# A graph and expert network: row list before counts, zero products in TensorE's waits, merge bases by ScalarE, shifts on GpSimd

**Trace summary.** One profiled execution on the slowest core, in us unless ns is written; L12 is line 12 of the kernel. 1 busy time (PEld: TensorE's weight loads), 2 busy tenths in 40 slices (PEclk: granted clock), 3 DMA queues, 4 the chain that ended last, 5 costly groups with the idle time before them and its releaser, 6 DMA issues.

```text
span 840.1 us, 14814 instructions
## 1 busy us (share of the span) xinstructions
PE 718.3 (86%) x5068; PEld 454.3 (54%) x5068; DVE 494.1 (59%) x1461; ACT 199.9 (24%) x365; POOL 205.6 (24%) x261
## 2 busy tenths in 40 slices
PE   2688999899888998886299995899999999799894
PEld 1455555555556785455255552688555455555441
DVE  6688998978889624986433332961233021350798
ACT  6112321111112131422010010433233121243123
POOL 3000000000005552421345532370000000130567
PEclk9999999999999989996599998799999999879798
DMA  8998999999995000213347764440700000500004
GB/s 334 361 409 337 370 359 364 373 345 364 372 346 212 2 1 1 103 73 139 119 120 251 251 223 141 184 200 9 295 0 1 0 1 0 202 3 1 0 1 122
DMA packets 29594, 146.78 MB, mean 175 GB/s; under 512 B 3946, under 2 KB 4322, under 8 KB 17613
## 3 DMA queue, kind: packets, MB, share of 16 engines
q1 hardware_dynamic: 25676, 133.21, 42.2%
q0 software_dynamic: 3840, 12.59, 4.0%
HBM read 131.30 MB, written 14.48 MB: 174 GB/s over the span
## 4 chain that ended last, share of the span: by engine, by line
PE 61%; DMA 16%; DVE 12%; POOL 4%; issue 4%; ACT 2%; POOLq 1%; DVEq 0%; SPq 0%; ACTq 0%
PE psum L1437 17%; DMA X<-in_edge_attr 12%; PE psum L1574 12%; PE psum L1490 7%; PE psum L1698 5%; PE psum L1709 5%; PE psum L1758 4%; PE psum L1479 3%; DVE psum L1349 3%; DMA spare<-in_edge_attr 2%; DVE ln_st L962 2%; PE psum L1495 2%; POOL ln_rs L660 1%; PE psum L1650 1%; PE psum L1688 1%
## 5 line engine op out<-in xcount | busy, mean ns | idle before, releaser
L660 POOL TENSOR_TENSOR ln_rs<-ln_ve,small 125x1 f32<-125x1 f32 x60 | 46.2, 770 | 185.2 <-DVE ln_ve L964 177.2
L1490 PE MATMUL psum<-X 128*32 128x128 f32 x1728 | 60.1, 281 | 30.7 <-DMA X<-in_edge_attr 22.3
L1027 DVE TENSOR_SCALAR spare<-U,X 128x200 bf16<-128x200 f32 x328 | 83.6, 318 | 0.0
L1490 PEld LDWEIGHTS psum<-X 128*32 128x32 f32 x1728 | 45.6, 111 | 51.2 <-DMA X<-in_edge_attr 35.6
L1574 PE MATMUL psum<-AT,hi 125*128 125x500 f32 (+1 forms) x240 | 57.4, 376 | 17.6 <-ACT hi L799 13.8
L1437 PE MATMUL psum<-HT,W 128*128 128x417 f32 (+1 forms) x192 | 67.3, 512 | 0.0
L791 ACT ACTIVATE X<-psum 128x128 f32<-128x128 f32 x81 | 22.4, 277 | 184.0 <-PE psum L1490 184.0
L1437 PE MATMUL psum<-HT,late 128*128 128x417 f32 (+1 forms) x144 | 56.1, 546 | 1.1 <-ACT HT L914 0.9
L1574 PEld LDWEIGHTS psum<-AT,hi 125*128 125x128 f32 x240 | 42.5, 203 | 25.9 <-ACT hi L799 14.6
L1022 DVE TENSOR_TENSOR spare<-U 128x500 bf16<-128x500 f32 x82 | 55.7, 679 | 0.3 <-issue 0.3
L1574 PE MATMUL psum<-AT,lo 125*128 125x500 f32 (+1 forms) x240 | 55.4, 369 | 0.0
(11 more groups left out here) (261 smaller groups left out, 1274.5 us busy)
## 6 DMA issues: line engine op xcount, KB each, us to landing
X<-in_edge_attr SPq DMA_DIRECT2D x54, 1024.0 KB, 6.9
spare<-in_edge_attr SPq DMA_DIRECT2D x27, 1024.0 KB, 7.0
picked_rows<-H SPq DMA_DIRECT2D x10, 512.0 KB, 2.7
U<-expert_rows SPq DMA_DIRECT2D x9, 512.0 KB, 7.1
W<-in_moe_w SPq DMA_DIRECT2D x8, 512.0 KB, 7.3
W<-in_w SPq DMA_DIRECT2D x2, 2048.0 KB, 10.7
late<-in_tv_w SPq DMA_DIRECT2D x1, 4096.0 KB, 14.8
W<-in_tv_w SPq DMA_DIRECT2D x1, 4096.0 KB, 12.5
```

Source lines behind the costliest of these rows:

```text
L660: pl.tensor_tensor(o, v, minus_half[0:v.shape[0], :], ALU.pow).then_inc(inv_std_ready, 1)
L1027: nc.vector.tensor_scalar(key_hot[s][:, j, :], iota_key, keys[s][:, j:j + 1], None, ALU.is_equal)
L1490: mm = nc.tensor.matmul(psum[s][HOT * f:HOT * (f + 1), 0:P], dst_hot[s][:, j, :], edge_rows[s][:, j * D + f * P:j * D + (f + 1) * P], star ...
```

**Old kernel.**

| What | Value |
|---|---|
| median of 3 runs (range) | 843.65 us (840.97 to 846.32) |
| profiled execution, its span | 841.87 us, 840.1 us |
| busy: PE, DVE, ACT, POOL | 86%, 59%, 24%, 24% of the span |
| chain that ended last: PE, DMA, DVE, POOL | 61%, 16%, 12%, 4% |
| mean granted clock of TensorE | 0.934 |
| granted clock, 520 to 540 us (PE busy 10.77 us) | 0.63 |
| granted clock, 540 to 560 us (PE busy 20.00 us, 103 products) | 1.00 |
| granted clock, 720 to 740 / 740 to 760 us | 0.74 / 0.84 |
| granted clock, 780 to 800 us | 0.74 |
| chain from 529.23 us: first 66 products of the second aggregation | 15.98 us |

**Task.**

```python
x = x + gnn0(layernorm(x), edge_attr, edge_index)      # messages, segment sum, update, gelu, norm
# mixture of experts, 2 of 8 per node
w, i = top_k(softmax(xn @ router_w.T), 2)
h = relu(einsum('lc,efc->lef', xn, w1_all) + b1_all)
x = x + sum_k(w_k * (einsum('lef,ecf->lec', h, w2_all) + b2_all)[i_k])
# second graph layer
agg = segment_sum(xn[src], dst);  h = (1 + eps) * xn + agg
h = relu(batch_norm(h @ W1 + b1)); h = relu(batch_norm(h @ W2 + b2));  x = x + xn + h
# merged feed-forward: gates, merged weights, residual norm
g = (relu(xn @ gfc1_w.T + gfc1_b) @ gfc2_w.T + gfc2_b).mean(nodes)
W1m = W1 + sum_e g[e] * tv_W1[e];   W2m = W2 + sum_e g[e] * tv_W2[e]
res = xn + relu(xn @ W1m.T + b1m) @ W2m.T + b2m
x = x + (res - mean) * rsqrt(var + eps) * lng + lnb
```

**Patch.** VectorE writes the list of rows ahead of the chunk counts, and GpSimd's first gather reads the list itself, ahead of the counts. The second set of expert weights is loaded once the first gather has landed. TensorE multiplies zeros (512 columns, bfloat16) at ten places where it waits. ScalarE copies the base weights of the second half of W1 and of W2 into PSUM, and VectorE adds to them there. All ten shifts of X are GpSimd's.

```diff
@@ -40,7 +40,6 @@
 NC3 = len(COLS)
 ADDED_LAST = 2
-POOL_SHIFTS = 6
 SPANS = [(0, 500), (500, 500), (1000, 250)]
 F32R_SAFE = 2048
@@ -371,7 +370,7 @@
         logits_in, exp_done, carried = sem("logits_in"), sem("exp_done"), sem("carried")
         xh_done, bias_done = sem("xh_done"), sem("bias_done")
-        shifted_by_pool, shifted_by_dve = sem("shifted_by_pool"), sem("shifted_by_dve")
+        shifted = sem("shifted")
         over_ready = sem("over_ready")
         split_hi, split_lo, split_used = sem("split_hi"), sem("split_lo"), sem("split_used")
@@ -489,6 +488,9 @@
             return ap[:, :, t * TP:(t + 1) * TP]
+
+        def by_slice(v):
+            return v.rearrange("p (k f) -> p k f", k=KT)
         def slot_reader(layer, k):
@@ -579,6 +581,7 @@
             ahead = Chunk(sp, "ahead")
             ahead.advance()
+            sp.wait_ge(tok_in[0], 16 * SUB)
             load_weights(1, ahead.weights())
             ahead.advance()
@@ -704,19 +707,25 @@
                 pl.sem_inc(passed, 1)
-            def gather(s, chunk, count):
-
-                take_list(fetch_list[s], row_index, chunk, count)
+            def fetch(s, rows):
+
                 for r in range(SUB):
                     pl.indirect_dma_start(tok[s][:, r, :], None, picked_rows[:, :],
-                                          bass.IndirectOffsetOnAxis(ap=fetch_list[s][:, r:r + 1], axis=0)).then_inc(tok_in[s], 16)
-
-            rest = chunk_rounds(pl)
-            ahead, done = Chunk(pl, "ahead"), Chunk(pl, "done")
+                                          bass.IndirectOffsetOnAxis(ap=rows[:, r:r + 1], axis=0)).then_inc(tok_in[s], 16)
+
+            def gather(s, chunk, count):
+
+                take_list(fetch_list[s], row_index, chunk, count)
+                fetch(s, fetch_list[s])
+
             pl.wait_ge(dummy_set, 16)
             pl.wait_ge(h1_stored, 16 * TILES)
             pl.wait_ge(index_ready, 1)
-            gather(0, ahead, 1)
+            fetch(0, row_index)
+            pl.sem_inc(listed, 1)
+            rest = chunk_rounds(pl)
+            ahead, done = Chunk(pl, "ahead"), Chunk(pl, "done")
+            ahead.advance()
             gather(1, ahead, 2)
             pl.wait_ge(index_ready, 2)
@@ -755,16 +764,13 @@
                 pl.tensor_tensor(H[:, t, :], H[:, t, :], rows[0:TP, 0, :], ALU.add).then_inc(bias_done, 1)
             emptied(pl, ("rows", 2))
-            for t in range(POOL_SHIFTS):
-                pl.tensor_tensor(X[:, t, :], X[:, t, :], rows[0:TP, 2, :], ALU.add).then_inc(shifted_by_pool, 1)
+            for t in range(TILES):
+                pl.tensor_tensor(X[:, t, :], X[:, t, :], rows[0:TP, 2, :], ALU.add).then_inc(shifted, 1)
             for t in range(TILES + 1):
                 if t < TILES:
                     inv_std("y", t)
                 if 1 <= t <= TILES - ADDED_LAST:
-                    if t <= POOL_SHIFTS:
-                        pl.wait_ge(shifted_by_pool, t)
-                    else:
-                        pl.wait_ge(shifted_by_dve, t - POOL_SHIFTS)
+                    pl.wait_ge(shifted, t)
                     pl.wait_ge(y_ready, t)
                     pl.tensor_tensor(X[:, t - 1, :], X[:, t - 1, :], H[:, t - 1, :], ALU.add).then_inc(out_ready, 1)
@@ -925,6 +931,12 @@
             frees(nc.scalar.activation(b1m, bank(("b1m",))[:, 0:2], ACT.Copy), ("b1m",))
             emptied(ac, ("b1m",))
+            for job, base in [(("merged_w1", 1), by_slice(ffn_w1)[:, :, P:2 * P])] + [
+                    (("merged_w2", k), ffn_w2[:, k * D:(k + 1) * D]) for k in range(2)]:
+                n = Q(job)
+                ac.wait_ge(bank_free[n % BANKS], n // BANKS)
+                acc = by_slice(bank(job)[:, :]) if job[0] == "merged_w1" else bank(job)[:, :]
+                nc.scalar.activation(acc, base, ACT.Copy).then_inc(bank_full[n % BANKS], 1)
             for m in range(2):
                 for q, (c, w) in enumerate(COLS):
@@ -1228,6 +1240,10 @@
             place(last, GROUPS[last][0])
             hots_of(last, GROUPS[last][0])
+            index(last - 1)
+            index(last)
+            settle()
+            nc.vector.tensor_copy(row_index, column_sum).then_inc(index_ready, 1)
             totals = carry[0:1, :]
             chain(nc.vector.tensor_tensor(chunk_hit, chunk_steps[0:1, :].unsqueeze(1).broadcast_to([1, EXPERTS, 4]),
@@ -1238,10 +1254,6 @@
             chain(nc.vector.tensor_scalar(rounds_f, rounds_f, TO_INT, TO_INT, ALU.add, ALU.subtract))
             nc.vector.tensor_scalar(moe_n[:, EXPERTS + 11:EXPERTS + 12], rounds_f, 1.0, None, ALU.subtract).then_inc(chunks_ready, 1)
-            index(last - 1)
-            index(last)
-            settle()
-            nc.vector.tensor_copy(row_index, column_sum).then_inc(index_ready, 1)
             chain(nc.vector.scalar_tensor_tensor(out=hole, in0=column_sum, scalar=1.0, in1=no_row, op0=ALU.is_lt, op1=ALU.mult))
             nc.vector.tensor_tensor(store_index, column_sum, hole, ALU.add).then_inc(index_ready, 1)
@@ -1347,48 +1359,45 @@
                 ve.wait_ge(dve, written)
                 ins = nc.vector.scalar_tensor_tensor(out=base if e == EXPERTS - 1 else into, in0=tv, scalar=gB[:, e:e + 1],
-                                                     in1=base if e == 0 else into, op0=ALU.mult, op1=ALU.add)
+                                                     in1=into, op0=ALU.mult, op1=ALU.add)
                 if ready:
                     frees(ins, ready)
...
                 return steps[0]
-            def opened(job):
-
-                n = Q(job)
-                ve.wait_ge(bank_free[n % BANKS], n // BANKS)
-                ve.sem_inc(bank_full[n % BANKS], 1)
-                return bank(job)
-
-            def by_slice(v):
-                return v.rearrange("p (k f) -> p k f", k=KT)
-
             settle()
             for m in range(2):
                 job = ("merged_w1", m)
-                acc = by_slice(opened(job)[:, :])
+                n = Q(job)
+                acc = by_slice(bank(job)[:, :])
+                if m == 0:
+                    ve.wait_ge(bank_free[n % BANKS], n // BANKS)
+                    ve.sem_inc(bank_full[n % BANKS], 1)
+                else:
+                    full(ve, job)
                 written = [steps[0]] * KT
                 for e in range(EXPERTS):
                     for k in range(0, KT, 2):
                         two, cut = slice(k, k + 2), slice(m * P, (m + 1) * P)
-                        written[k] = merge(e, acc[:, two, :],
-                              by_slice(ffn_w1)[:, two, cut], by_slice(tv_w1[:, e, :])[:, two, cut],
-                              written[k], job if e == EXPERTS - 1 and k == KT - 2 else None)
+                        base, tv = by_slice(ffn_w1)[:, two, cut], by_slice(tv_w1[:, e, :])[:, two, cut]
+                        if m == 0 and e == 0:
+                            did(nc.vector.scalar_tensor_tensor(out=acc[:, two, :], in0=tv, scalar=gB[:, 0:1], in1=base,
+                                                               op0=ALU.mult, op1=ALU.add))
+                            written[k] = steps[0]
+                        else:
+                            written[k] = merge(e, acc[:, two, :], base, tv, written[k],
+                                               job if e == EXPERTS - 1 and k == KT - 2 else None)
             ve.wait_ge(landed["tv_w2"], 16)
-            accs = [opened(("merged_w2", k)) for k in range(2)]
             written = [steps[0]] * 2
             for e in range(EXPERTS):
                 for k in range(2):
+                    job = ("merged_w2", k)
+                    if e == 0:
+                        full(ve, job)
                     cut = slice(k * D, (k + 1) * D)
-                    written[k] = merge(e, accs[k][:, :], ffn_w2[:, cut], tv_w2[:, e, cut], written[k], ("merged_w2", k) if e == EXPERTS - 1 else None)
-            emptied(ve, ("rows", 2))
-            for t in range(POOL_SHIFTS, TILES):
-                ins = nc.vector.tensor_tensor(X[:, t, :], X[:, t, :], rows[0:TP, 2, :], ALU.add)
-                if t < TILES - ADDED_LAST:
-                    ins.then_inc(shifted_by_dve, 1)
-                else:
-                    did(ins)
+                    written[k] = merge(e, bank(job)[:, :], ffn_w2[:, cut], tv_w2[:, e, cut], written[k],
+                                       job if e == EXPERTS - 1 else None)
             def residual(t):
@@ -1408,6 +1417,7 @@
                 nc.vector.scalar_tensor_tensor(out=h, in0=h, scalar=ln_mv[:, t, 0:1], in1=rows[0:TP, 1, :],
                                                op0=ALU.subtract, op1=ALU.mult).then_inc(y_scaled, 1)
+            ve.wait_ge(shifted, TILES)
             for t in range(TILES - ADDED_LAST, TILES):
                 ve.wait_ge(y_ready, t + 1)
@@ -1426,6 +1436,11 @@
                     pe.wait_ge(bank_free[n % BANKS], loops + n // BANKS)
                 return psum[n % BANKS]
+
+            def keep_busy(b, n):
+
```

(25 more changed lines are left out.)

**Predicted.** Where the change acts, TensorE was taken as starved or at half clock, elsewhere busy without a gap, so gains carry to the end. First gather 5, aggregation 2, gate layer 3, merges 3.5: 843.65 - 13.5 = 830.2 us, range 823 to 837.

**After the run.** Run time stayed within half a per cent, down by 0.46%.

The changed kernel takes 837.63 us (median of 20 runs, 830.87 to 842.57), the kernel before 843.76 us (20 runs, 835.15 to 848.96). The medians lie 6.1 us apart; the ratio counts fast executions alone, leaving out those over 1.5% above the fastest of their kernel, and is 0.9954, with a 95% interval of 0.9932 to 0.9977: 3.9 us gained, between 1.9 and 5.7. The forecast was 830 us, with a range of 823 to 837.

What follows compares the result with a forecast made beforehand.

Steps and rivals of the forecast that it cites:

- the zero products: Four places where TensorE waits: full clock shortens the work behind; the study later puts the prediction's step at 7 us.
- First gather: Last one-hot vector to first expert product: earlier fetch, held-back second weights and full-clock transposes, counted as 5 us.
- The list ahead of the counts: First gather: with the list first and no register reads, the row fetch begins about 2.3 us earlier.
- holding the second expert weights back: First gather: loading the second weights later takes about 2 us more from the landing of the rows.
- the 24 zero products may end a little after the rows land: First gather, ahead of the first transposes: the reason given for counting only 5 us.
- Second aggregation: Edge aggregation: its first 66 products took 0.242 us each against 0.194 later, some 3 us lost; 2 us counted.
- Gate layer: First eight passes took 5.58 us, the next eight 2.97; TensorE dense afterwards, so with shorter transposes 3 us gained.
- Merges and tail: Merges: 1.5 us on second weights, about 1.2 on w1's second half, 0.9 from gate products; 3.5 us counted.
- forecast 0.9 us on the gate products: Part of the merges term: faster gate products give 0.9 us.
- Ten shifts on GpSimd: Shifts grow from 7.86 to about 13.1 us, end near the first output variance's readiness; the tail keeps the gain.
- The way to a slower kernel that the prediction named: 96 zeros outlast waits by 3 us in four places, shifts delay the tail 2 us: near 858 us; chance 0.04.

**Why the prediction was wrong.**

The prediction forecast 830.2 us, 13.5 us gained; 3.9 us were. It was right that the kernel gets faster, and wrong about the size. The main cause is shown by the runs: the zero products, which were to give about 7 of those microseconds by keeping TensorE at full clock, give nothing in sum. With all 96 left out and the rest of the change kept, the stretch from VectorE's last one-hot vector for the row lists to the last sum took 426.31 us, with them 426.36, in the kernel before 430.35; the timed ratios to the kernel before, 0.9969 without zeros and 0.9954 with them, lie inside each other's intervals. What they win in the gate layer (2.4 us) they lose behind the first gather (1.0 us) and in the aggregation (1.25 us). The 4 us gained are there without them: 2.8 us from the first gather, 0.8 us ahead of the first output product. Each of these stretches is one execution, and single stages move by 1.6 to 1.7 us with the clock, as told at the end, so nothing means within about that much.

- **First gather, to the first expert product: forecast 5 us, measured 1.80.** The list ahead of the counts was worth a little more than forecast: the fetch began 2.8 us sooner after the last one-hot vector (2.3 forecast), and without any zeros the first expert product came 2.8 us sooner. Of the 2 us from holding the second expert weights back, for which the prediction had no row and which no kernel tried alone, there were 0.4: from the last gather's issue to the landing it was 4.3 us, against 4.7 us to the first transposes before. The step that failed most is "the 24 zero products may end a little after the rows land", for which 0.7 us were taken off: they ended 2.4 us after. They start behind the read of the counts, 3.2 us after the list is ready, and the first of them run at half clock. With 12 zeros instead of 24 the stage fell by 2.35 us, with the transposes still at 1.47 us.
- **Second aggregation, from the first sum of returned rows to the up layer: forecast 2 us gained, measured 1.1 us lost.** At full clock the products did reach the products with the scaled identity, which add each node's own row, 1.2 us sooner, where no gap followed (38.71 us after the first returned rows with the zeros and later weight loads, 39.95 us without zeros). But in the changed kernel TensorE then stood still for 2.31 us. The gap went when only the 4 MB of up and down weights were loaded later, with TensorE's instructions unchanged (63.86 to 61.56 us), and it went when all zeros were left out; it stayed, at 3.18 us, when only the 15 zeros ahead of this aggregation were. This fits a fetch of TensorE's instructions that is late behind the weight loads and whose place depends on how many instructions stand ahead: in the four kernels with a gap the first identity product starts 2.5 to 2.6 us after a packet of an instruction queue that moves among the loads. Against it stands that in the kernel before and in the one without zeros such a packet, among the same loads, is recorded just as these products start, with no gap, so the packet alone does not make one; with the later loads it moves alone, 2.6 to 2.7 us ahead of them, with no gap. The Trainium skill, Runtime: NRT & Kernel Launch, section Instruction fetch mechanics, says that the sequencer streams instructions through its own DMA queue in blocks of 16 KiB and that the cost is mostly hidden; the packets here fit that size (0.02 MB), and if the gap is such a fetch, it was not hidden. No run shows what TensorE waited for, so the fetch is argued and the part of the loads is shown.
- **Gate layer, from the last down eviction to its sum: forecast 3 us, measured 2.49.** Right: the first eight passes took 3.04 us for 5.58, and without zeros 5.47 again. In the four kernels with the same zeros here whose clock did not fall at the start of this stage it was 4.1 us (53.92 us for 58.04), and no run shows what decides between the two.
- **Merges and tail, from the gate sum to the last sum: forecast 3.5 us, measured 0.91.** The merges did get shorter, by 2.57 us; that they set the first output product was the step that failed. In the kernel before, TensorE's 48 hidden-layer products ended only 0.6 us ahead of the merges by the profile's modelled ends (809.62 and 810.21), so little more could be won before they set it instead; it was 0.82 us. With ScalarE's base copies taken back alone, the merges took 2.83 us longer and the first output product came 1.08 us later. The forecast 0.9 us on the gate products was not there either: from the gate products to the products that make the bias rows it took 2.45 us before and 2.48 us after. The eight zeros ahead of the hidden layer brought nothing: with them these products began at 10.62 us after the gate sum and ended at 28.48, without any zeros at 9.94 and 28.47; and in two runs (12 zeros behind the first gather; none ahead of the aggregation), where the granted clock was at 0.50 until about 14 us after the gate sum instead of 12, the zeros held them until 12.0 us and the end came at 30.2.
- **Ten shifts on GpSimd** cost nothing to be seen, as forecast, though no kernel tried them alone: they ended 3 us ahead of the first output variance, and the tail took 26.29 us against 26.38.

The way to a slower kernel that the prediction named, zeros that outlast their waits, is what happened in two places: by 2.4 us behind the first gather, and by 0.9 us ahead of the hidden layer, where the end did not move. Beyond the 0.7 us above it had been priced only as a rival.

**What to carry to other kernels.**

Work that fills a wait of an engine on the chain is paid for as soon as it outlasts the wait (2.4 us here), and here its first part ran at the slow clock that it was to end (behind the first gather 0.43 us from one zero product to the next): size it by the slow rate and from the moment at which the engine really gets there, not from the moment at which the data it waits for is made. Before a shorter stage on one engine is counted, look when the other engine that feeds the same consumer ends; here 2.6 us of merges were worth what stood between the two ends. Where the first phase of a kernel is noisy, compare stages from an event behind it: stages with the same instructions and the same clock agreed within 0.1 us (up and down layers, 136.83 or 136.84 us in seven of eight traces), far below the interval of twenty timed runs. Look at the granted clock first: where it differs, the same stage moves by 1.6 to 1.7 us.

**What the runs showed of the hardware.**

- TensorE's 512-column bfloat16 products took 0.23 us each at full clock (ten recorded in 2.32 us, ahead of the gate layer) and 0.45 us each at half (eight in 3.59 us, ahead of the hidden layer). The Trainium skill, TensorE: Matmul & The Clock Gate, gives 215.7 and 426.7 ns from start to start for 512 columns; the traces agree within 8%, their figures including the last product's own length.
- The gap ahead of the identity products was 2.31 to 3.18 us in the four kernels that had it. In two of them the granted clock fell behind it (0.51 and 0.52 in one stretch of 2 us) and the stage took 1.6 us more from there on; in the other two it stayed at 1.00, with the same instructions behind the gap. So the same kind of stall cost its own length or 1.5 to 1.65 times that.
- Such falls come in some executions and not in others with the same instructions there: the up and down layers took 136.83 or 138.53 us, the gate layer with its zeros 53.92 or 55.6, gate sum to first output product 28.3 or 30.0.
- In one execution each, the first gather's rows landed only 0.4 us sooner after their last issue when the 1 MB of expert weights was no longer loaded beside them.
